# The third attention layer and the grouped experts in one block, walked by 512 tokens

**Trace summary.** The page is one execution under the profiler, slowest core; times in us unless marked ns, Lnnn a source line. Parts: engine busy times, 40 slices in busy tenths (PEclk is TensorE's granted clock), DMA queues, the critical chain, the costliest instruction groups (busy, mean ns, idle before and its releaser), DMA issues. The chain is left out here.

```text
span 1497.4 us, 23067 instructions
## 1 busy us (share of the span) xinstructions
PE 1318.9 (88%) x7572; PEld 1009.8 (67%) x7572; DVE 1076.2 (72%) x2235; ACT 923.1 (62%) x1392; POOL 879.5 (59%) x619
## 2 busy tenths in 40 slices
PE   8789999797788887779769999998898469999998
PEld 7767787365366666746657787885466448787786
DVE  6535455596699999979767766776576768778765
ACT  4468888553688886557546665555665346555554
POOL 4168898300799999822037775663155147566565
PEclk9689999897899999899789999999999679999999
DMA  7021111000000000040044346344000145344442
GB/s 257 1 59 50 43 49 28 2 2 1 1 1 1 1 0 0 0 171 2 1 115 125 124 129 177 127 127 162 2 1 1 57 100 129 122 132 121 129 126 86
DMA packets 51574, 103.46 MB, mean 69 GB/s; under 512 B 6248, under 2 KB 10928, under 8 KB 49936
## 3 DMA queue, kind: packets, MB, share of 16 engines
q1 hardware_dynamic: 51472, 102.17, 22.4%
HBM read 99.99 MB, written 2.16 MB: 68 GB/s over the span
## 5 line engine op out<-in xcount | busy, mean ns | idle before, releaser
L1563 POOL TENSOR_TENSOR RA<-RW 128x1024 f32<-128x1024 f32 x128 | 246.7, 1965 | 88.2 <-ACT RW L1524 88.2
L891 ACT ACTIVATE PS<-PS 128x512 f32<-128x512 f32 (+1 forms) x260 | 151.1, 582 | 205.7 <-PE PS L677 204.7
L996 POOL TENSOR_TENSOR l3f_hid_rest<-RW,l3f_hid_high 128x512 fp32r<-128x512 f32 x132 | 170.3, 1290 | 132.8 <-ACT l3f_hid_high L883 130.1
L996 POOL TENSOR_TENSOR l2f_hid_rest<-RW,l2f_hid_high 128x512 fp32r<-128x512 f32 x128 | 165.3, 1292 | 130.2 <-ACT l2f_hid_high L883 128.9
L996 POOL TENSOR_TENSOR l0f_hid_rest<-RW,l0f_hid_high 128x512 fp32r<-128x512 f32 x128 | 165.6, 1295 | 56.9 <-ACT l0f_hid_high L883 47.8
L949 DVE TENSOR_TENSOR RW<-RW,PS 128x512 f32<-128x512 f32 (+1 forms) x260 | 178.5, 687 | 8.9
L1594 PE MATMUL PS<-identf,RA 128*128 128x128 f32 x1024 | 140.0, 288 | 37.0 <-DVE RA L1485 33.1
L1594 PEld LDWEIGHTS PS<-identf,RA 128*128 128x128 f32 x1024 | 118.4, 147 | 72.5 <-DVE RA L1485 69.1
L1485 DVE SCALAR_TENSOR_TENSOR RA<-RA,RW,PS 128x1024 f32<-128x1024 f32 x128 | 157.0, 1277 | 11.3 <-ACT PS L1530 10.7
L1530 ACT ACTIVATE PS<-RA 128x1024 f32<-128x1024 f32 x128 | 130.1, 1026 | 54.3 <-DVE RA L1485 51.8
L949 DVE TENSOR_TENSOR RW<-RD,PS 128x512 f32<-128x512 f32 x128 | 88.0, 688 | 99.7 <-ACT PS L891 90.7
(11 more groups left out here) (367 smaller groups left out, 3308.5 us busy)
## 6 DMA issues: line engine op xcount, KB each, us to landing
RD<-l2f_kept SPq DMA_DIRECT2D x128, 256.0 KB, 3.6
RB<-l3f_kept SPq DMA_DIRECT2D x128, 256.0 KB, 3.7
RD<-l0f_kept SPq DMA_DIRECT2D x32, 256.0 KB, 3.1
RA<-in_w SPq DMA_DIRECT2D x2, 2048.0 KB, 10.3
RA<-in_wg SPq DMA_DIRECT2D x2, 1024.0 KB, 9.8
RA<-in_wu SPq DMA_DIRECT2D x2, 1024.0 KB, 11.8
RA<-in_wd SPq DMA_DIRECT2D x2, 1024.0 KB, 13.7
RC<-in_wg SPq DMA_DIRECT2D x1, 2048.0 KB, 8.3
```

Of the source, the lines that this page charges most:

```text
L891: act.activation(gate, gate, e.func, bias=st.bias).then_inc(e.acted, 1)
L996: pool.tensor_tensor(rest, hid, high, ALU.subtract).then_inc(e.hidden_ready, 1)
L1563: pool.tensor_tensor(*pair_scores(r, h), ALU.add).then_inc(added, 1)
```

**Old kernel.**

| | us |
|---|---|
| median of 3 runs (lowest to highest) | 1495.45 (1492.94 to 1496.26) |
| the profiled execution's own time | 1499.46 |
| its span in the profile | 1497.4 |
| TensorE matmul busy | 1318.9 (88%) |
| VectorE busy | 1076.2 (72%) |
| ScalarE busy | 923.1 (62%) |
| GpSimd busy | 879.5 (59%) |

**Computes.**

```python
def _layernorm(x, axis=-1, eps=1e-05):
    m = jnp.mean(x, axis=axis, keepdims=True)
    v = jnp.var(x, axis=axis, keepdims=True)
    return (x - m) / jnp.sqrt(v + eps)

# seventh: q, k, v of 16 heads of 64
scores = jnp.einsum('bqhd,bkhd->bhqk', q, k) / TEMP
attn = jax.nn.softmax(scores, axis=-1)
out = jnp.einsum('bhqk,bkhd->bqhd', attn, v).reshape(b, sq, N_HEAD * VALUE_DIM)
out = out @ Wo + bo + residual
mu = jnp.mean(out, axis=-1, keepdims=True)
var = jnp.var(out, axis=-1, keepdims=True)
return (out - mu) * jax.lax.rsqrt(var + EPS) * ln_gamma + ln_beta

# eighth
scores = jax.nn.sigmoid(x @ gate_w.T)
sc = scores + gate_bias[None, :]
group_scores = jax.lax.top_k(sc.reshape(T, G, E // G), 2)[0].sum(-1)   # 8 groups, the best 4 kept
...
_, tidx = jax.lax.top_k(masked, K)                                     # 8 of 64
tw = jnp.take_along_axis(scores, tidx, axis=1)
tw = tw / (tw.sum(-1, keepdims=True) + 1e-20)
...
hmid = jax.nn.silu(x @ wg) * (x @ wu)
acc = acc + cw[:, None] * (hmid @ wdn)                                 # for every expert

x = x + _L3_xattn_ref(_layernorm(x, axis=-1), ctx_1024, ctx_1024, ...)
x = x + _L3_ffn_ref(_layernorm(x, axis=-1), ...)
```

**Change tried.** Both sublayers go into one block of engine programs. The norms, the transposes, the logits and the choice are done for 4 tiles at a time: for block 0 (and part of block 1) inside the attention's tile loop, for the others inside the expert steps of the block before. Mean and variance come from `bn_aggr` on VectorE in place of six small operations; the inverse root is a power with one Newton step on GpSimd in place of a Sqrt on ScalarE and a reciprocal; the scaling of each tile is an Identity activation on ScalarE in place of a `tensor_scalar` on VectorE; gamma and beta are applied on GpSimd; the sigmoid of the router is a Tanh with a multiply-add. The last attention tile is finished inside the first two expert steps. The down weights are loaded once the values are folded, to another place, and several buffers move in SBUF.

```diff
+    dve.memset(k.root[:], -0.5).then_inc(k.zeroed, 1)
...
-        if first:
+        if e.by_block:
+            pe.wait_ge(e.nm.xl_ready, j + 1)
+        elif first:
             pe.wait_ge(e.nm.xl_ready, NB)
...
+            if late:
+                late(j, c)
...
-class PostNorm:
...
+class StaggeredNorms:
+    TURN = (7, 4, 4, 4)
...
+    def moments(self, dve, own, q, ready):
+        own.wait()
+        for t in range(TPB * q, TPB * (q + 1)):
+            mm = dve.bn_aggr(self.k.aggr[:, t, :], self.k.stats[:, t, :])
+        mm.then_inc(ready, 1)
+    def inverse_root(self, pool, own, q, ready, done):
+        tiles = slice(TPB * q, TPB * (q + 1))
+        mean, var = (self.k.aggr[:, tiles, j] for j in range(2))
+        shift, step, root = (self.k.mom[:, j, tiles] for j in (5, 6, 7))
+        pool.wait_ge(ready, q + 1)
+        own.settle(pool.tensor_scalar(var, var, 1.0, EPS, ALU.mult, ALU.add))
+        own.settle(pool.tensor_tensor(root, var, self.k.root[:], ALU.pow))
+        own.settle(pool.tensor_tensor(step, var, root, ALU.mult))
+        own.settle(pool.tensor_tensor(step, step, root, ALU.mult))
+        own.settle(pool.tensor_scalar(step, step, -0.5, 1.5, ALU.mult, ALU.add))
+        own.settle(pool.tensor_tensor(root, root, step, ALU.mult))
+        own.settle(pool.tensor_tensor(shift, mean, root, ALU.mult))
+        pool.tensor_scalar(shift, shift, -1.0, 0.0, ALU.mult, ALU.add).then_inc(done, 1)
+    def scale(self, act, src, q):
+        for t in range(TPB * q, TPB * (q + 1)):
+            mm = act.activation(self.k.XN[:, t, :], src[:, t, :], ACT.Identity, bias=self.k.mom[:, 5, t:t + 1],
+                                scale=self.k.mom[:, 7, t:t + 1])
+        return mm
+    def post_scale(self, act, q):
+        act.wait_ge(self.post_root, q + 1)
+        self.scale(act, self.k.XN, q).then_inc(self.post_scaled, 1)
+    def add_beta(self, pool, q):
+        x = self.k.X[:, bass.ts(q, TPB), :]
+        pool.tensor_tensor(x, x, over(self.k.row("ln_beta"), 1, TPB), ALU.add).then_inc(self.beta_added, 1)
+    def post_gamma(self, pool, own, q):
+        xn = self.k.XN[:, bass.ts(q, TPB), :]
+        pool.wait_ge(self.post_scaled, q + 1)
+        own.mark(pool.tensor_tensor(xn, xn, over(self.k.row("ln_gamma"), 1, TPB), ALU.mult))
+    def post_add(self, pool, own, q):
+        x, xn = self.k.X[:, bass.ts(q, TPB), :], self.k.XN[:, bass.ts(q, TPB), :]
+        own.wait()
+        pool.wait_ge(self.beta_added, q + 1)
+        pool.tensor_tensor(x, x, xn, ALU.add).then_inc(self.post_added, 1)
+    def count(self, dve, own, q):
+        dve.wait_ge(self.post_added, q + 1)
+        for t in range(TPB * q, TPB * (q + 1)):
+            own.mark(dve.bn_stats(self.k.stats[:, t, :], self.k.X[:, t, :]))
+        own.wait()
+    def normalise(self, act, q):
+        act.wait_ge(self.root, q + 1)
+        act.wait_ge(self.post_added, q + 1)
+        self.scale(act, self.k.X, q).then_inc(self.xn_ready, 1)
+    def turn(self, pe, q):
         k = self.k
+        pe.wait_ge(self.xn_ready, q + 1)
+        for t in range(TPB):
+            mm = pe.transpose(k.PS[:, self.TURN[q], bass.ts(t, P)], k.XN[:, TPB * q + t, :], k.identf[:])
+        mm.then_inc(self.xt_turned, 1)
+    def store(self, act, q):
         k = self.k
+        act.wait_ge(self.xt_turned, q + 1)
+        act.activation(k.XT[:, bass.ts(q, BLK)], k.PS[:, self.TURN[q], :], ACT.Copy).then_inc(self.xt_ready, 1)
+        act.activation(self.XH[:, bass.ts(q, BLK)], k.PS[:, self.TURN[q], :], ACT.Copy).then_inc(self.xh_ready, 1)
+    def subtract(self, dve, q):
+        k = self.k
+        dve.wait_ge(self.xt_ready, q + 1)
+        dve.wait_ge(self.xh_ready, q + 1)
+        src = k.PS[:, self.TURN[q], :] if q else k.XT[:, 0:BLK]
+        dve.tensor_tensor(self.XL[:, bass.ts(q, BLK)], src, self.XH[:, bass.ts(q, BLK)],
+                          ALU.subtract).then_inc(self.xl_ready, 1)
...
-    STARTS, TURNED, STORED, KEPT = 2, 26, 27, 31
-    BANK = (4, 5, 4, 5)
+    PARTS = ((0,), (1,), (2, 3), (4,), (5,), (6,), (7,), (8,), (9,), (10,), (11, 12, 13), (14, 15, 16, 17), (18,),
+             (19,), (20,), (21,), (22,))
+    TURNED, STORED, KEPT = 26, 27, 31
...
+    def score(self, pe, nm, gate, q):
+        pe.wait_ge(nm.xt_ready, q + 1)
+        pe.wait_ge(nm.xh_ready, q + 1)
+        if q >= 2:
+            pe.wait_ge(self.wt_ready, q)
+        for t in range(TPB):
+            mm = pe.matmul(self.logits[q][:, bass.ts(t, E3)], self.k.XT[:, bass.ts(TPB * q + t, P)], gate, start=True,
+                           stop=True)
+        mm.then_inc(self.logits_ready, 1)
+    def squash(self, act, q):
+        act.wait_ge(self.logits_ready, q + 1)
+        act.activation(self.logits[q], self.logits[q], ACT.Tanh, scale=0.5).then_inc(self.exped, 1)
...
-            dve.wait_ge(r.exped, 1)
+            dve.wait_ge(r.exped, q + 1)
+            dve.tensor_scalar(W, r.logits[q], 0.5, 0.5, ALU.mult, ALU.add).then_inc(r.unsquashed, 1)
+            dve.wait_ge(r.unsquashed, q + 1)
...
+            sp.wait_ge(vw_ready, 2 * B)
+            sp.dma_start(k.RB[:, 4096:8192], k.dram["wd3"]).then_inc(k.l3d_loaded, 16)
...
+            def first_blocks(t):
+                if t in (6, 10):
+                    sn.moments(dve, own, (t - 6) // TPB, sn.post_var)
+                elif t in (9, 13):
+                    sn.count(dve, own, t // TPB - 2)
+                    sn.moments(dve, own, t // TPB - 2, sn.var)
+                if t == 11:
+                    sn.subtract(dve, 0)
+                for piece in range((t - 12) * 6, (t - 11) * 6):
+                    if 0 <= piece < r.PIECES:
+                        r.vector(dve, own, 0, piece)
...
+                if t >= 3:
+                    add_out(t - 3)
+                    own.mark(count_tile(dve, k, k.XN, t - 3, out_added, t - 2, None))
+                first_blocks(t)
+            total(NT - 1)
...
+            def late(j, c):
+                q = j + 1
+                if j == 0:
+                    if c == 0:
+                        finish_tile(NT - 2)
+                    elif c == 1:
+                        finish_tile(NT - 1)
+                if q < NB:
+                    if c == 6:
+                        sn.subtract(dve, q)
+                    if 8 <= c < 8 + len(r.PARTS):
+                        for piece in r.PARTS[c - 8]:
+                            r.vector(dve, own, q, piece)
+                if j + 2 < NB:
+                    if c == 4:
+                        sn.moments(dve, own, j + 2, sn.post_var)
+                    elif c == 25:
+                        sn.count(dve, own, j + 2)
+                        sn.moments(dve, own, j + 2, sn.var)
+            experts_vector(dve, ex, count=False, late=late)
...
+            for t in range(NT - 1):
+                if t == 10:
+                    sn.store(act, 0)
+                elif t == 11:
+                    r.squash(act, 0)
+                store_p(t)
+                ahead.finish(act, t, ahead.span(t // 4, t % 4))
+                if t in (6, 10):
+                    sn.post_scale(act, t // TPB - 1)
+                elif t in (9, 13):
+                    sn.normalise(act, t // TPB - 2)
+                if t + 3 < 2 * B:
+                    store_vw(t + 3)
+                if t + 2 < NT:
+                    exp(t + 2)
+                    ahead.round(act, ahead.span((t + 2) // 4, (t + 2) % 4))
+            act.preload_act_table(ex.func)
+            r.store(act, 0)
+            def late(j, c):
+                if j == 0 and c == 0:
+                    store_p(NT - 1)
+                    ahead.finish(act, NT - 1, ahead.span(NB - 1, NB - 1))
+                    act.wait_ge(k.l3d_loaded, 16)
+                    later.round(act, later.first[0])
+                elif j == 0 and c == 1:
+                    act.wait_ge(out_ready, NT)
+                    later.finish(act, 0, later.first[0])
+                if j + 1 < NB:
+                    if c == 5:
+                        sn.store(act, j + 1)
+                    elif c == 7:
+                        r.squash(act, j + 1)
+                if j + 2 < NB:
+                    if c == 8:
+                        sn.post_scale(act, j + 2)
+                    elif c == 29:
+                        sn.normalise(act, j + 2)
+            experts_scalar(act, ex, r, late=late)
...
+            own = Tally(pool, gps)
+            for t in range(NT):
+                pool.wait_ge(summed, t + 1)
+                pool.tensor_tensor(heads(SS[t % 4]), heads(SS[t % 4]), over(rec[t % 4], 2, C),
+                                   ALU.mult).then_inc(normed, 1)
+                ahead.subtract(pool, t, ahead.span(t // 4, t % 4))
+                if t < NB:
+                    sn.add_beta(pool, t)
+                elif t in (5, 9):
+                    sn.inverse_root(pool, own, t // TPB - 1, sn.post_var, sn.post_root)
+                elif t in (7, 11):
+                    sn.post_gamma(pool, own, t // TPB - 1)
```

(155 more changed lines are left out.)

280 lines of the change are left out of this document (111 added, 169 removed).

**Estimate beforehand.** Dependences bound the kernel between attention and experts, TensorE the experts behind. Sum: -48.1 + 2.8 + 4.5 - 2 + 13 + 4 + 6 - 2 = -22 us, so 1474 us, with 1461 to 1486 holding it 8 times in 10.

**Effect.** The edit saved 1.4% of the run time.

| | us |
|---|---|
| before, median of 4 runs (lowest to highest) | 1495.86 (1492.94 to 1499.57) |
| changed, median of 4 runs (lowest to highest) | 1474.83 (1473.52 to 1476.80) |
| ratio, 95% interval | 0.9859 [0.9834, 0.9885] |
| span of the profiled execution, before and changed | 1497.4 and 1474.0 |

The changed kernel is 21 us faster. From its page: the span, TensorE's busy time, and two of the rows of 40 slices (36.9 us each).

The account below looks back on a forecast made before the run.

Parts of the forecast that it names:

- The gap goes out (48.1 us): Between the last attention product and the matmul waiting for the first weighted expert step: the change removes these 48.1 us.
- two steps' products: Kept from that stretch: the first two expert steps' gate and up products, 12 matmuls, 2.8 us at full clock.
- The attention's loop gets 13 us longer: Little slack there: tiles 12 to 15 take in the 10.5 us choice, others moments, roots, scaling, transposes and logits; 13 us.
- the first weights: Before the first multiplication they still need transpose, DRAM and spread; the rest of attention covers part, 4 us stay.
- the overlapping drain: At the end of attention: its drain overlaps the first expert steps, 2 us less.
- The steps take 8.5 us more (4.5 + 6 - 2): Expert steps: 4.5 us of moved transposes and logits, 6 of GpSimd bursts, less 2 of half-clock time.
- the added transposes and logits: Those of blocks 1 to 3 move among the expert steps, about 4.5 us more on TensorE.
- half clock: TensorE runs at half clock around the stretch between attention and experts; some 2 us of this go.
- GpSimd's bursts: In the expert steps, gamma, additions and two chains of eight small operations delay the down products: 6 us for all blocks.
- ScalarE's scaling: In the attention loop, counted among the work that makes up the estimated 13 us.

**Why the prediction was right.**

The prediction was 1474 us, and the median is 1474.83. The mechanism was right: the bare chain goes, and the loop and the steps pay a part of it back. That the number fits to 1 us is partly luck. Two terms missed by about 4 us each, in opposite directions, and one thing that made the gain possible was not in the prediction.

**Main cause.** Between attention and experts stood a serial chain of two norms over all 16 tiles, transposes, logits, one block's choice and a trip through DRAM. In the kernel before, 48.1 us lay between the end of the last attention product and the matmul that waits for the first weighted expert step. In the changed kernel that matmul starts at 1178.9, 0.3 us before the last attention product ends. With the changed kernel's norms of blocks 0 and 1 and choice of block 0 put behind the attention loop, still by 4 tiles and with the new arithmetic, the time was 1493.5 us, against 1474.8: hiding them is worth 18.7 of the 21 us (in that bare chain block 1's norm held up block 0's by at most 1.5 us, so at least 17).

**The gap goes out (48.1 us), and two steps' products stay.** Right. From GpSimd's division of the second attention tile to the matmul that waits for the first weighted step it took 131.2 us (1079.9 to 1211.1) and now takes 101.6 (1077.3 to 1178.9), 29.6 less. The prediction's terms for that stretch were -48.1, +2.8, +13, +4 and -2, together -30.3.

**The attention's loop gets 13 us longer.** The direction and the reason, too little slack, were right, but the size was split wrongly with the next term: from the second tile's division to the last one's it took 76.4 us and now takes 93.8, 17.4 more. With 22 of the choice's 23 pieces put behind the loop this stretch took 80.8 us, so the norms of blocks 0 and 1 and block 0's transposes and logits cost 4.4 us in it and the choice 13.0, more than the 10.5 us that it took outside. Part of that is stretching: three of its operations took 1.11, 1.36 and 1.24 us beside GpSimd's in place of 0.30, 0.30 and 0.22. With those 22 pieces behind the loop the whole time was 1476.2 us, the same as the changed kernel's. So moving the choice into the loop gained nothing; what the loop hides, for 4.4 us, is the norms.

**The two steps' products and the first weights: 2.8 + 4 us, less 2 for the overlapping drain.** Too much: the stretch's -29.6 us are -48.1 for the gap, +17.4 for the loop and +1.1 for these three together, where the prediction had 4.8. This miss and the loop's (17.4 for 13) cancel. The spread of the first weights lands while TensorE does two steps' gate and up products and the last tiles' attention products.

**The steps take 8.5 us more (4.5 + 6 - 2).** Right in sum: from the start of the waiting matmul to the end it was 286.3 us and is 295.1, 8.8 more. Counted from the first of GpSimd's 132 operations on the hidden values (33 to a block), the changed kernel is 3.5 us late by the 37th, 7.8 by the 73rd and 8.5 by the 97th, and no later behind it; blocks 0 and 1 hold another block's norms, and block 2 only the transposes, logits and choice of block 3. Of its parts, two are borne out: the added transposes and logits are 1.8 and 3.0 us of matmuls (4.5 in the prediction), and the 9 matmuls that ran at half clock behind the gap (0.43 us apart, against 0.23) no longer do, which gives the predicted 2 us. For the rest, about 6 us, the prediction named GpSimd's bursts. The traces bear this out in a small part only. TensorE's idle time behind the waiting matmul grew by 2.8 us (10.0 to 12.8), and its waits, by waiting line and releaser (us in total, times, longest), are in the changed kernel

```profile
PE PS L678 <- DVE RW L960: 5.8, 9, 1.1
PE PS L678 <- POOL l3f_hid_rest L1007: 2.3, 4, 0.7
```

and in the kernel before

```profile
PE PS L675 <- DVE RW L949: 12.8, 6, 8.1
PE PS L675 <- POOL l3f_hid_rest L996: 1.2, 2, 0.7
```

The 8.1 of the kernel before is the wait at the gap's end, so 4.7 are of the steps. The waits on GpSimd grew by 1.1 us and those on VectorE by 1.1. The other 3 us or so stand in TensorE's busy time; no run tells what they are. How much of VectorE's share is the compressed choice, and how much the stretching beside GpSimd, was not isolated either.

**What the prediction did not have: the engine of the scaling.** It took ScalarE's scaling for a cost in the loop. That the scaling is not stretched there is a condition of the gain, and ScalarE gives it. With the scaling on VectorE in the same loop and steps the time was 1497.3 us, as slow as before the change. The 128x128 scaling took 0.34 us in the kernel before, with GpSimd idle, and 1.17 in the median and up to 2.98 in the loop and the steps. With a form of the same instruction that also sums the row (0.40 us, never stretched) in the same places the kernel took 1478.0 us. Neither half of the change does it alone: staggered norms with VectorE's plain scaling gained nothing, and the new arithmetic in the old order took 1509.5 us, 12 more than before.

The Trainium skill, page "SBUF — State Buffer", section "Who interferes with whom", says that VectorE shares a pair of SBUF ports with GpSimd as an exclusive lock. A VectorE instruction in a two-port mode, which the plain `tensor_scalar` can take and the form that writes out its accumulator cannot, contends for it, and so does one with two SBUF inputs beside a GpSimd instruction that reads SBUF. The durations agree: the plain scaling (1.17 us against 0.34) and the two-input operations (1.11 against 0.30) stretch, the summing form and ScalarE's Identity do not. That it is a port, and not something else that the two engines share, no trace shows.

By the second tile's division the changed kernel was already 2.6 us ahead in the profiled execution (1077.3 against 1079.9); 2.2 of them were there at the end of the sixth sublayer, where the change moves only the places of some hidden buffers. They are hardly the change's: the kernel before with only the new arithmetic in its two norms behind the attention, which is the old one up to there, came to the same division at 1077.0. With them the sum closes: -2.6 - 29.6 + 8.8 = -23.4, the difference of the spans; the medians differ by 21.0.

**What to carry to other kernels.**

Between two stages bound by different things, look for the time from the last product of one to the first matmul of the next that waits on new data. Work by block so that this chain runs inside the first stage, and expect that stage to slow by what its pacing engine takes on: here the norms fitted in for 4.4 us, and the choice, at 13.0 us, brought nothing. Before you move a small SBUF to SBUF operation into a stretch where GpSimd is busy, don't take its duration from a row where GpSimd was idle: give it to ScalarE, or use a form that doesn't stretch, and measure it there. An operation that is slower alone (0.48 us on ScalarE against 0.34 on VectorE) can be the one that makes the overlap possible.

**What the runs showed of the hardware.**

- A plain 128x128 float32 `tensor_scalar` in SBUF took 0.33 us at the least, 1.17 in the median and 2.98 at the most beside GpSimd's `tensor_tensor` operations; the form with a row sum took 0.37 to 0.41 in the same places, plus 0.08 for reading the sum, and ScalarE's Identity 0.48 to 0.49.
- Two-input VectorE operations in SBUF stretched too: 128x256 from 0.42 to 1.24 and 1.35 us, 128x64 from 0.22 to 1.24, and to 1.80 in one case.
- GpSimd's power took 1.02 us for 128x4 and 2.92 for 128x16, where its other operations of both sizes take 0.19 to 0.22: between these two sizes that is 0.16 us for each further element in a partition ((2.92 - 1.02) / 12).
- A chain of eight dependent GpSimd operations on 128x4 took about 3.0 us (1120.55 to 1123.53 in the changed kernel), 0.27 to 0.29 from one to the next apart from the power.
